# Three float32r matmuls on split operands in place of one float32 matmul, in both MLPs of a four-layer cross-attention kernel

## What was changed

Before an MLP block's weights are used, ScalarE rounds the 128x2048 tile to a float32r copy (`w_high`) and VectorE leaves the remainder in the weight's own slot (`w_low`). The normalised input and each GELU result are written to one of two 128x512 buffers, from which VectorE makes a high and a low half. Each product becomes high x high, low x high and high x low in the same PSUM group. The halves lie over memory that is idle in the MLP: a third of `ks`, and `xT`, `v`, `pt` and `wide`. So the load of the next batch's input moves from down1 to down2 of layer 3, after up3, and three rows of `ks` are written again at the end of a batch, ahead of the output's stores in the queue.

```diff
+MLP_ORDER = ["up0"] + [w for f in range(1, NFB) for w in (f"up{f}", f"down{f - 1}")] + [f"down{NFB - 1}"]
...
-        steps += [("xT", n, "mid", c) for c in range(NC)]
+        steps += [("split", n, 0)] + [("xT", n, "mid", c) for c in range(NC)] + [("split", n, 1)]
         if n == 0:
             steps.append(("ctx_in",))
-        for f in range(NFB):
-            steps += [("up", n, f, m) for m in range(NC)]
-            if f:
-                steps.append(("down", n, f - 1))
-            if n == 0 and f == 1:
+        for i, name in enumerate(MLP_ORDER):
+            f = int(name[-1])
+            steps += [("up", n, f, m) for m in range(NC)] if name[:2] == "up" else [("down", n, f)]
+            if i + 2 < len(MLP_ORDER):
+                steps.append(("split", n, i + 2))
+            if n == 0 and name == "up1":
                 steps.append(("norm", 2, "ctx"))
-        if n == 0:
-            steps.append(("mask_in",))
-        steps += [("down", n, NFB - 1), ("mlp_out", n)]
+            if n == 0 and name == "down2":
+                steps.append(("mask_in",))
+        steps.append(("mlp_out", n))
...
+        w_low = over("w_low", [P, WSLOTS, NC, D], w_at)
+        w_high = over("w_high", [P, 2, NC, D], ks_at + 2 * 2 * 4 * S * 4)
+        x_high = over("x_high", [P, NC, S], xT_at)
+        x_low = over("x_low", [P, NC, S], v_base + NT * D * 4)
+        hid_high = over("hid_high", [P, 2, NC, S], pt_at)
+        hid_low = over("hid_low", [P, 2, NC, S], wide_at)
+        whole = [denT, rden]
...
-                            sp.wait_ge(norm_done, N_NORM[("norm", 3, "mid")])
+                        elif kind == "down" and n == 3 and step[2] in (0, 2):
                             if step[2] == 0:
+                                sp.wait_ge(norm_done, N_NORM[("norm", 3, "mid")])
                                 sp.dma_start(cx, tokens(A["ctx_2048"], b + 1)).then_inc(next_in, 16)
                             else:
+                                wait_ring_full(sp, ("up", 3, NFB - 1, NC - 1))
                                 sp.dma_start(xn, tokens(A["x"], b + 1)).then_inc(next_in, 16)
...
+                    sp.wait_ge(down_done, N_DOWN[("down", 3, NFB - 1)])
+                    sp.dma_start(ks[96:99, 2].bitcast(F32), ks[96:99, 1].bitcast(F32)).then_inc(next_in, 16)
...
-                            wait_moved(pe, ("xT", n, "mid", NC - 1))
-                            last = project_T(take_ring(step), n, f"up{f}", (m * P, (m + 1) * P), xT, chunks)
+                            pe.wait_ge(w_split_done, N_SPLIT[("split", n, MLP_ORDER.index(f"up{f}"))])
+                            high, low = halves(n, f"up{f}")
+                            o, cols = take_ring(step), slice(m * P, (m + 1) * P)
+                            for c in range(NC):
+                                if f == 0 and m == 0:
+                                    pe.wait_ge(halves_done, N_HALVES[("xT", n, "mid", c)])
+                                nc.tensor.matmul(o[:, :], high[:, c, cols], x_high[:, c, :], start=(c == 0), stop=False)
+                                nc.tensor.matmul(o[:, :], low[:, c, cols], x_high[:, c, :], start=False, stop=False)
+                                last = nc.tensor.matmul(o[:, :], high[:, c, cols], x_low[:, c, :], start=False, stop=(c == NC - 1))
                             last.then_inc(ring_full, 1)
                         elif kind == "down":
                             f = step[2]
                             need_weight(n, f"down{f}")
-                            wait_moved(pe, ("up", n, f, NC - 1))
+                            pe.wait_ge(w_split_done, N_SPLIT[("split", n, MLP_ORDER.index(f"down{f}"))])
+                            pe.wait_ge(halves_done, N_HALVES[("up", n, f, NC - 1)])
                             if f == 0:
                                 wait_probs(pe, SINDEX[("score", n, L.units - 1, L.slots - 1)])
-                            wt = w_ap(n, f"down{f}")
+                            high, low = halves(n, f"down{f}")
                             for t in range(NT):
+                                o, cols = score_banks[:, t, :], slice(t * P, (t + 1) * P)
                                 for m in range(NC):
-                                    last = nc.tensor.matmul(score_banks[:, t, :], wide[:, f % 2, m, t * P:(t + 1) * P], wt[:, m, :],
-                                                            start=(f == 0 and m == 0), stop=(f == NFB - 1 and m == NC - 1))
+                                    nc.tensor.matmul(o, hid_high[:, f % 2, m, cols], high[:, m, :], start=(f == 0 and m == 0), stop=False)
+                                    nc.tensor.matmul(o, hid_low[:, f % 2, m, cols], high[:, m, :], start=False, stop=False)
+                                    last = nc.tensor.matmul(o, hid_high[:, f % 2, m, cols], low[:, m, :], start=False,
+                                                            stop=(f == NFB - 1 and m == NC - 1))
...
+                            if kind == "xT" and step[2] == "mid":
+                                i = N_HALVES[step]
+                                dst = whole[i % 2][:, :]
+                                if i > 2:
+                                    act.wait_ge(halves_done, i - 2)
...
+                        elif kind == "split":
+                            j = step[2]
+                            act.wait_ge(*w_landed(n, MLP_ORDER[j]))
+                            if j >= 2:
+                                wait_weights_used(act, n, MLP_ORDER[j - 2])
+                            nc.scalar.activation(halves(n, MLP_ORDER[j])[0], w_ap(n, MLP_ORDER[j]), ACT.Copy).then_inc(w_high_done, 1)
...
-                            if f >= 2:
-                                act.wait_ge(down_done, N_DOWN[("down", n, f - 2)])
-                            nc.scalar.activation(wide[:, f % 2, m, :], ring_bank(step)[:, :], ACT.Gelu_apprx_tanh,
+                            i = N_HALVES[step]
+                            act.wait_ge(halves_done, i - 2)
+                            nc.scalar.activation(whole[i % 2][:, :], ring_bank(step)[:, :], ACT.Gelu_apprx_tanh,
                                                  bias=bup[n][:, f * NC + m:f * NC + m + 1]).then_inc(free_of(step), 1)
...
+                        elif kind == "split":
+                            high, low = halves(n, MLP_ORDER[step[2]])
+                            dve.wait_ge(w_high_done, N_SPLIT[step])
+                            nc.vector.tensor_tensor(low, w_ap(n, MLP_ORDER[step[2]]), high.bitcast(F32), ALU.subtract
+                                                    ).then_inc(w_split_done, 1)
+                        elif kind == "up" or (kind == "xT" and step[2] == "mid"):
+                            i = N_HALVES[step]
+                            dve.wait_ge(free_of(step), RINDEX[step] // RING + 1)
+                            if kind == "up":
+                                f, m = step[2:]
+                                high, low = hid_high[:, f % 2, m, :], hid_low[:, f % 2, m, :]
+                                if f >= 2:
+                                    dve.wait_ge(down_done, N_DOWN[("down", n, f - 2)])
+                            else:
+                                high, low = x_high[:, step[3], :], x_low[:, step[3], :]
+                            own(nc.vector.tensor_copy(high, whole[i % 2][:, :]))
+                            nc.vector.tensor_tensor(low, whole[i % 2][:, :], high.bitcast(F32), ALU.subtract
+                                                    ).then_inc(halves_done, 1)
```

More of the change, by code:

```diff
@@ L66 @@
 UNITS = [(L.n, u) for L in LAYERS for u in range(L.units)]
+MLP_ORDER = ["up0"] + [w for f in range(1, NFB) for w in (f"up{f}", f"down{f - 1}")] + [f"down{NFB - 1}"]
 def mlp_weights(n):
-    out = [(n, "up0")] + [(n, w) for f in range(1, NFB) for w in (f"up{f}", f"down{f - 1}")]
-    return out + [(n, f"down{NFB - 1}")]
+    return [(n, name) for name in MLP_ORDER]
 WEIGHTS = [(0, "v"), (0, "k"), (0, "q"), (0, "o"), (1, "k"), (1, "v")] + mlp_weights(0)
@@ L234, in build, with place, over @@
         sems = []
-        w = sb("w", [P, WSLOTS, NC, D])
+        def place(name, shape, dt=F32):
+            at = -(-nc.sbuf_base // 32) * 32
+            return at, sb(name, shape, dt)
+        def over(name, shape, at, dt=F32R):
+            return nc.alloc_sbuf_tensor_at(name, shape, dt, offset=at)
+        w_at, w = place("w", [P, WSLOTS, NC, D])
         x = sb("x", [P, NT, D])
         ctxT = sb("ctxT", [P, NC, S])
-        xT = sb("xT", [P, NC, S])
+        xT_at, xT = place("xT", [P, NC, S])
         at = sb("at", [P, NC, S])
-        v = sb("v", [P, 8, D])
+        v_base, v = place("v", [P, 8, D])
         cx = v[:, 0:NT, :]
         xn = v[:, NT:2 * NT, :]
-        wide = sb("wide", [P, 2, NC, D])
+        wide_at, wide = place("wide", [P, 2, NC, D])
         qs = sb("qs", [P, QB, 4, S], F32R)
-        ks = sb("ks", [P, UB, 2, 4, S], F32R)
```

(23 more changed lines are left out.)

## The program it belongs to

```python
def _L0_xattn_ref(...):
    ...
    hidden = out + residual
    residual = hidden
    y = layer_norm(hidden, ln2_w, ln2_b)
    y = jax.nn.gelu(y @ fc_w + fc_b, approximate=True)
    y = y @ proj_w + proj_b
    return residual + y

def _L3_xattn_ref(...):
    ...
    out = rmsnorm(attn_out, postnorm_w)
    out = jax.nn.gelu(out @ mlp_w1 + mlp_b1) @ mlp_w2 + mlp_b2
    return out + residual

x = _L0_xattn_ref(x, ctx_2048, ...)
x = _L1_xattn_ref(x, ctx_2048, ...)
x = _L2_xattn_ref(x, ctx_2048, ...)
x = _L3_xattn_ref(ctx_2048, x, ...)
```

## Baseline

| what | value |
|---|---|
| time, median of 3 runs | 4064.78 us (4060.91 to 4065.4) |
| profiled execution, span | 4061.8 us |
| TensorE (PE) busy | 3664.7 us, 90% of the span |
| VectorE (DVE) busy | 1524.0 us, 38% |
| ScalarE (ACT) busy | 1182.8 us, 29% |
| GpSimd (POOL) busy | 293.1 us, 7% |
| PE clock granted | 9 tenths or more in all 40 slices |

### Profiler output for the unedited kernel

The page is one execution under the profiler, slowest core; times in us unless marked ns, Lnnn a source line. Parts: engine busy times, 40 slices in busy tenths (PEclk is TensorE's granted clock), DMA queues, the critical chain, the costliest instruction groups (busy, mean ns, idle before and its releaser), DMA issues. The chain is left out here.

```text
span 4061.8 us, 39552 instructions
## 1 busy us (share of the span) xinstructions
PE 3664.7 (90%) x14128; PEld 1769.3 (44%) x14128; DVE 1524.0 (38%) x2784; ACT 1182.8 (29%) x1404; POOL 293.1 (7%) x228
## 2 busy tenths in 40 slices
PE   6998899989899899998989989999898989989989
PEld 3445543434344454343444455444343445544434
DVE  3415543640340554354043055435304305453530
ACT  2312333341231233333123123333412313333330
POOL 3000010100100001100010000111001000011000
PEclk9999999999999999999999999999999999999999
DMA  7222143512522215341262221634025222163402
GB/s 141 62 93 37 27 80 69 80 30 83 104 70 83 43 22 93 60 76 30 84 110 64 87 39 22 109 51 74 24 97 96 74 83 32 22 110 54 83 11 104
DMA packets 153857, 275.16 MB, mean 68 GB/s; under 512 B 15584, under 2 KB 22436, under 8 KB 153656
## 3 DMA queue, kind: packets, MB, share of 16 engines
q1 hardware_dynamic: 153668, 272.55, 33.1%
HBM read 157.15 MB, written 4.19 MB: 40 GB/s over the span
## 5 line engine op out<-in xcount | busy, mean ns | idle before, releaser
L950 ACT ACTIVATE pt<-score_banks 128x1024 f32<-128x1024 f32 x768 | 760.0, 1022 | 879.3 <-PE score_banks L811 482.4
L682 PE MATMUL bank<-xT,w 128*128 128x512 f32 x1664 | 754.9, 600 | 26.5 <-ACT xT L923 23.1
L682 PEld LDWEIGHTS bank<-xT,w 128*128 128x128 f32 x1664 | 315.5, 192 | 381.2 <-issue 364.1
L1078 DVE TENSOR_REDUCE mcol<-bank 128x1 f32<-128x512 f32 x512 | 348.0, 688 | 321.9 <-PE bank L779 317.0
L807 PE MATMUL score_banks<-qs,ks 99*128 99x512 f32 (+1 forms) x1280 | 432.3, 415 | 19.5 <-ACT pt L950 16.6
L880 PE MATMUL score_banks<-w,wide 128*128 128x512 f32 x1024 | 443.4, 592 | 0.0
L1061 DVE TENSOR_REDUCE mcol<-score_banks 128x2 f32<-128x1024 f32 x256 | 311.3, 1223 | 188.5 <-PE score_banks L770 170.0
L1075 DVE CUSTOM_DVE_ANT_0 bank<-bank,wide 128x512 f32<-128x512 f32 x416 | 284.5, 708 | 259.4 <-PE bank L779 258.8
L779 PE MATMUL bank<-ks,qs 97*128 97x512 f32 (+1 forms) x768 | 324.7, 439 | 59.0 <-DVE mcol L1078 33.3
L1140 DVE TENSOR_TENSOR score_banks<-score_banks,r_down 128x512 f32<-128x512 f32 x32 | 22.4, 700 | 802.7 <-PE score_banks L880 802.7
L807 PEld LDWEIGHTS score_banks<-qs,ks 99*128 99x128 f32 (+1 forms) x1280 | 235.5, 191 | 158.9 <-ACT pt L950 73.5
(11 more groups left out here) (112 smaller groups left out, 2986.0 us busy)
## 6 DMA issues: line engine op xcount, KB each, us to landing
ks<-k_high SPq DMA_DIRECT2D x136, 256.0 KB, 5.7
w<-in_up SPq DMA_DIRECT2D x32, 1024.0 KB, 5.1
w<-in_down SPq DMA_DIRECT2D x32, 1024.0 KB, 5.2
qs<-q_high SPq DMA_DIRECT2D x112, 256.0 KB, 6.8
ks<-k_full SPq DMA_DIRECT2D x72, 256.0 KB, 7.0
w<-in_v SPq DMA_DIRECT2D x17, 1024.0 KB, 5.3
w<-in_q SPq DMA_DIRECT2D x16, 1024.0 KB, 5.5
qs<-q_full SPq DMA_DIRECT2D x64, 256.0 KB, 6.5
```

Of the source, the lines that this page charges most:

```text
L682: last = nc.tensor.matmul(o[:, :], wt[:, c, cols[0]:cols[1]], src[:, c, :], start=(c == 0), stop=(c == NC - 1))
L950: nc.scalar.activation(pt[:, i % PTB], score_banks[:, 2 * (i % 2):2 * (i % 2) + 2, :], ACT.Exp, scale=L.scale).then_inc(exp_done, 1)
L1078: ins = nc.vector.tensor_reduce(col, bank[:, :], AX.X, ALU.max)
```

## On the chip

The kernel now needs 3.8% less time.

| | before | after |
|---|---|---|
| time, median | 4062.85 us (4056.84 to 4065.4, 4 runs) | 3904.1 us (3902.59 to 3913.51, 4 runs) |
| ratio after / before | | 0.9619, 95% interval 0.9596 to 0.9641 |
| profiled execution, span | 4061.8 us | 3902.5 us |
| PE busy | 3664.7 us | 3483.8 us |
| DVE busy | 1524.0 us | 1843.0 us |

The account below looks back on a forecast made before the run. The prediction took TensorE alone to set the pace inside the MLPs. From 4064.8 us it took 157 us saved on 1,024 products and added 18 us for work not hidden: 3926 us, range 3900 to 3962.

Parts of the forecast that it names:

- TensorE sets the pace, and the splits hide in steady state: Inside the MLPs TensorE alone sets the pace; up-block splits, about 8.4 us VectorE and 5 us ScalarE, fit inside 11.3 us.
- A float32r matmul starts every 0.235 us: In the MLPs a product of three float32r matmuls takes 0.705 us, 0.153 us less, saving 157 us over 1,024 products.
- The added work costs 18 us: Work not hidden at the starts of MLPs and at the ends of batches adds 18 us to the run.
- The wait for input halves: At the start of an MLP, first products wait for input halves at VectorE's pace, 1 to 2 us, eight times.
- The ends of the batches: At a batch's end the output's stores wait for the last down block, 1 to 2 us, four times.
- The rival: In the MLPs long rows of float32r matmuls come at 0.40 us, a product costs 1.20 us, total about 4430 us; slower 0.05.

## Review

### Why the prediction was right, and where its sizes were off

**The main cause.** The kernel went from 4062.85 to 3904.1 us because TensorE alone sets the pace inside the two MLPs, and three float32r matmuls of 512 columns take it 0.680 us where one float32 matmul takes 0.858 us. There are 1,024 products in a run, so 1,024 x 0.178 = 182 us go. With only the matmuls undone, one float32 matmul for each product and all the splitting kept, the kernel took 4086.75 us: 182.7 us more than the change. The gain is the matmuls', all of it.

**"TensorE sets the pace, and the splits hide in steady state": right.** Behind the start of an MLP the trace of the change has PE busy in 68.00 of 68.00 us with VectorE at 32.42 us, and a block at 10.88 us where it was 13.73 us. With a third of the MLP matmuls left out PE was still busy in 34.82 of 35.00 us there. The Trainium skill, VectorE: DVE Perf Modes, section on the TRN2 errata, gives a float32 two-operand pass as (N + 151) / 0.96 ns, which is 691 ns for 512 columns and 2291 ns for 2048; this trace agrees, with 0.69 us and 2292 ns.

**"A float32r matmul starts every 0.235 us": the mechanism right, the size off.** That distance was read from the score matmuls of layer 1. In the long rows of the MLPs it is 0.2267 us, so a product saves 0.178 us and not 0.153, and the term is 182 us and not 157. The distance is nearer to the isolated 216 ns that the Trainium skill gives for 512 columns (TensorE: Matmul & The Clock Gate, Back-to-back issue gap); the same section's 131 ns for a sustained stream of weight loads and matmuls is not borne out by any row of full 128x128 matmuls here.

**"The added work costs 18 us": too small, and not for the reasons given.** The prediction had two terms: 8 to 16 us because the first products of the eight MLPs wait for their input halves, and 4 to 8 us because the stores at the four ends of a batch wait for the last down block. With the float32 matmul put back and the rest kept, the kernel took 25 us more than before (18 to 37 us by the interval), and the trace of the change gives 182.3 - 159.3 = 23 us: what the matmuls should have saved less the difference of the spans.

- The wait for input halves cost almost nothing. PE waited for the normalised input before the change too, 1.0 to 1.1 us ahead of each MLP's first product, 8.2 us in all. After it the wait is 1.6 to 2.0 us in layer 0 and 0.5 us in layer 3, 8.9 us in all.
- What the MLPs lost was not in the prediction. They saved 168.4 us between first and last product, 13.9 us less than the matmuls should have given. PE stood idle in them for 7.6 us, the four waits in the first up blocks of layer 0: the first GELU stood in ScalarE's order behind the split of a weight that had not landed, and behind a table load of 1.28 us that had been hidden before. The other 6.3 us are longer busy time of PE: after, it is 17.9 us over what 1,024 products at 0.680 us make (714.2 for 696.3), and before, it was 11.6 us over (890.2 for 878.6 at 0.858 us). Some of them are matmuls 0.43 us apart at the lower clock: the mean granted clock of layer 0's four MLPs was 0.98, 1.00, 1.00 and 1.00 before, and 0.98, 0.98, 0.98 and 0.96 after.
- The ends of the batches cost more than the prediction allowed, and its reason is not enough. Between the batches PE waits 10.3 to 10.6 us instead of 7.5 to 7.6, three times, 8.7 us in all, and the end of the run comes 3.4 us later: 12.1 us. With three of the four stores sent ahead of the last down block's end the time stayed at 3905.1 us, and the trace shows the DMA queue waiting 2.5 us instead for the three rows of `ks` that the change writes again at a batch's end: two things end at about the same moment, and taking away one shows the other.

These add up to 26 us; the rest of the run, between the MLPs, was 3 us shorter than before, which was not traced.

**Why the sum held.** The saving was put 25 us too low and the cost 5 us too low by the trace, 7 us by the run with the float32 matmul. The two errors partly cancel, and 3926 us was forecast where 3904.1 us was measured. That the cost came out near 18 us is luck: of its two terms one came to about 1 us and the other to 12, and 14 us came from delays that had no term.

**The rival, that float32r matmuls in long rows come only at their recorded 0.40 us and the time rises to about 4430 us, is out.** The records are still 389 to 404 ns long, yet the starts are 0.2267 us apart, and the block is 10.88 us.

### What to carry to other kernels

Price a matmul by the distance between starts in a long unbroken row of its kind, not by its recorded duration. Another stage's distance can differ: it was 0.233 us in the scores and 0.2267 us in the MLPs. Where one engine is busy without a gap, as PE was here for 68.00 of 68.00 us, work that is given to idle engines is hidden in the middle of the stage, but it has to be counted at the start, where an engine's fixed order can put a wait for a late load, and here a table load of 1.28 us behind it, ahead of work that others need, and at the end, where one small copy can replace the stores as the last thing to land. To price such added work by itself, keep it and undo only the part that is meant to gain.

### What was not expected of the hardware

Weight loads of the full 128x128 array overlap with the matmul before them. In the kernel after, the load for a matmul starts together with the matmul before it (PEld is the weight load):

```profile
224.19 0.39 PE L910 MATMUL bank<-x_high,w_high 128*128 128x512 f32 x1
224.19 0.19 PEld L911 LDWEIGHTS bank<-x_high,w_low 128*128 128x128 f32 x1
...
224.41 0.39 PE L911 MATMUL bank<-x_high,w_low 128*128 128x512 f32 x1
```

Each load takes 0.19 us in the records, and a load with its matmul still comes every 0.2267 us. The Trainium skill (TensorE: Matmul & The Clock Gate, Part 3, The mechanism) says in its list of what overlaps that weight loads overlap with matmuls under way only when they go to different row groups, though its text above the list also names a background weight buffer. Here every load and every matmul covers all 128 rows, and they overlap; so the trace differs from the list, and it decides.

The distance between float32r matmuls is 0.2267 us in the MLPs and about 0.233 us in the scores, in the same trace (at a granted clock of 1.00 both from 210 to 278 us, in an MLP, and from 404 to 444 us, in scores). Waits and signals put among the down matmuls left it at 0.2266 us. What makes the difference stays open.
